# Four graph layers over one 4096 x 4096 adjacency: direct term and row sums of the first layer moved to its last stages, and its last turn moved behind the second layer's first pair

## The diff under test

The direct term leaves the stage that sweeps quarters 2 and 3 the second time and goes to the stage of the third sweep (`FIRST_AT` from `C_AT + 5` to `F_AT + 2`). `xT` is then loaded by two transfers into the room of `T1`, half the nodes on each half of the partitions, and the weight stands on both halves. Its PSUM banks are 0 and 1 in place of 4 and 5. The attention weights use banks 2 and 3. Fourteen visits of that stage lose row additions (one row on the eight of quarter 2, three on the two of quarter 3); the stages of the third sweep gain them: one row on the eight visits of quarter 2 and three on the last two of quarter 3. Products are copied before the codes of the visit ahead, where such a visit makes codes. Slots get new numbers by the time of their last use. The last turn, and its copies, stand behind the second layer's first pair, and the first pair's instructions wait for the last use of the room that they write, not for that turn.

```diff
...
         later = mask_low.bitcast(BF16).rearrange("p (j c) -> p j c", c=HALF)
-        xT_sb = signs_words[0:F, :]
+        xT_sb = work[:, 0:NB * F]
...
         TURN_QUARTERS = (0, 1, 2, 3, 3, 2, 1, 0, 0, 1, 2, 3)
-        TURN_BANKS = (0, 4, 0, 4, 0, 6, 4, 0, 6, 4, 0, 4)
+        TURN_BANKS = (0, 4, 0, 4, 0, 6, 4, 0, 6, 4, 0, 6)
...
         C_AT = len(visits)
-        visits += [Visit(2, g, (1,), chain=(0, g), rows=(1,)) for g in range(NS)]
-        visits[C_AT + 2:C_AT + 2] = [Visit(3, g, (1,), rows=(1, 2, 3)) for g in (6, 7)]
+        visits += [Visit(2, g, (1,), chain=(0, g)) for g in range(NS)]
+        visits[C_AT + 2:C_AT + 2] = [Visit(3, g, (1,)) for g in (6, 7)]
...
         G_AT = len(visits)
-        visits += [Visit(2, g, (2,), counts=(3, g), rows=(2, 3)) for g in range(NS)]
+        visits += [Visit(2, g, (2,), counts=(3, g), rows=(1, 2, 3)) for g in range(NS)]
         H_AT = len(visits)
-        visits += [Visit(3, g, (2,), chain=(3, g)) for g in range(NS)]
+        visits += [Visit(3, g, (2,), chain=(3, g), rows=() if g < 6 else (1, 2, 3)) for g in range(NS)]
         for v in visits[E_AT:F_AT]:
             v.late_count = True
         TURNS_AT = (NS, 2 * NS, B_AT, C_AT, C_AT + 4, D_AT, E_AT, None, F_AT + 2, G_AT, H_AT, None)
         COUNT_TURN_AT = (C_AT, E_AT, F_AT + 2, H_AT)
-        WEIGHTS_AT, ATT_AT, FIRST_AT = C_AT + 2, C_AT + 4, C_AT + 5
-        NORMS_AT = (F_AT + 3, G_AT + 1, H_AT + 1)
+        ATT_AT, FIRST_AT = C_AT + 4, F_AT + 2
+        NORMS_AT = (F_AT + 4, G_AT + 1, H_AT + 1)
...
                 signed_n += 1
+        place = {r: p for r, p in zip(sorted(range(RING0), key=lambda r: last_use[r]), (1, 5, 4, 3, 2, 0))}
+        for a in visits:
+            a.slot = place[a.slot]
+            a.room = ring[:, a.slot] if a.slot < RING else spare[:, a.slot - RING]
+        slot_after = [max(a.t for a in visits if a.slot == r) for r in range(RING0)]
         turns0 = 3 * NQ
-        slot_after = last_use[0:RING]
...
                 if n == 0:
-                    pe.wait_ge(xT_in, 16)
-                if n < 2:
-                    pe.wait_ge(first_read, 1)
-                else:
+                    pe.wait_ge(xT_in, 32)
+                    pe.wait_ge(turn_read, 8)
+                if n >= 2:
                     pe.wait_ge(first_read, 1 + 2 * (n - 1))
+                rows = slice(n // 2 * F, (n // 2 + 1) * F)
                 for c in range(8):
-                    b = n * 8 + c
-                    mm = nc.tensor.matmul(ps[:, 4 + n % 2, c * F:(c + 1) * F], xT_sb[:, b * P:(b + 1) * P], w_first[:],
+                    b = n % 2 * 8 + c
+                    mm = nc.tensor.matmul(ps[:, n % 2, c * F:(c + 1) * F], xT_sb[rows, b * P:(b + 1) * P], w_first[rows],
                                           start=True, stop=True)
                 mm.then_inc(first_ready, 1)
             def att_weights():
                 pe.wait_ge(weights_made, 2)
-                pe.wait_ge(turn_read, 4)
-                nc.tensor.matmul(ps[:, 5, 0:3 * F], gatWT_sb[:], winT_sb[:], start=True, stop=True).then_inc(
+                pe.wait_ge(counts_read, 1)
+                nc.tensor.matmul(ps[:, 2, 0:2], gatWT_sb[:], gat_a_sb[:], start=True, stop=True)
+                nc.tensor.matmul(ps[:, 3, 0:3 * F], gatWT_sb[:], winT_sb[:], start=True, stop=True).then_inc(
...
                         pe.wait_ge(counts_read, m)
+                        pe.wait_ge(first_read, 1)
...
                     pe.wait_ge(base_read, 2 * NQ)
-                if a.begins[i] and n == 6:
+                if a.begins[i] and n == 10:
...
                     pe.wait_ge(counts_copied, 2 * NQ)
                     turn_row_sums(0, NB - CB, 3, visits[H_AT - 1])
-            turn(LAST_TURN)
...
                             hidden(q - 1, 2 * (m - 11) + 1)
                         mask_products(q, m, r).then_inc(pair_used, 1)
+                    if q == 0 and m == 0:
+                        turn(LAST_TURN)
...
                     act.wait_ge(based, SLOTS)
-                    act.wait_ge(first_read, 9)
+                    act.wait_ge(first_read, 1)
...
             for a in visits:
-                if a.t in TURNS_AT:
+                if a.t in TURNS_AT and not visits[a.t - 1].chain:
                     copy_product(act, TURNS_AT.index(a.t))
                 if a.t and visits[a.t - 1].base and visits[a.t - 1].base[1] == NS - 1:
                     read_base(visits[a.t - 1].q)
                 if a.t in COUNT_TURN_AT:
                     m = COUNT_TURN_AT.index(a.t)
                     copy_counts(m, COUNT_QUARTERS[m])
-                if a.t == C_AT:
-                    act.wait_ge(based, SLOTS)
-                    act.wait_ge(counts_made, NS)
-                    act.dma_start(xT_sb, xT).then_inc(xT_in, 16)
...
                     copy_product(act, 7)
-                if a.t == len(visits) - 1:
-                    copy_product(act, LAST_TURN)
+                    for h in range(2):
+                        act.dma_start(xT_sb[h * F:(h + 1) * F, :], xT[:, h * (N // 2):(h + 1) * (N // 2)]).then_inc(xT_in, 16)
+                if a.chain and a.t + 1 in TURNS_AT:
+                    copy_product(act, TURNS_AT.index(a.t + 1))
...
                         act.wait_ge(diag_cut, m + 1)
-                    act.wait_ge(pair_used, q * PAIRS + m + 1)
+                    if q == 0 and m == 0:
+                        act.wait_ge(tile_multiplied, visits[slot_after[4]].multiplied)
+                    else:
+                        act.wait_ge(pair_used, q * PAIRS + m + 1)
                     nc.scalar.activation(negs[:, pair], ring[:, r, 2 * pair:2 * pair + 2, :], ACT.Relu,
                                          scale=-1.0).then_inc(negs_made, 1)
                     if m % 2 == 0:
                         act.wait_ge(negs_made, q * PAIRS + m + 1)
+                        if q == 0 and m == 0:
+                            act.wait_ge(tile_multiplied, visits[slot_after[3]].multiplied)
                         nc.scalar.activation(less[:, pair], negs[:, pair], ACT.Sign).then_inc(less_made, 1)
+                    if q == 0 and m == 0:
+                        copy_product(act, LAST_TURN)
...
                 dve.wait_ge(first_read, 2 * n + 2)
-                V.tensor_tensor(Y[:, blocks, :], ps[:, 4 + n % 2, :].rearrange("p (c f) -> p c f", f=F),
+                V.tensor_tensor(Y[:, blocks, :], ps[:, n % 2, :].rearrange("p (c f) -> p c f", f=F),
                                 Y[:, blocks, :], ALU.add).then_inc(first_read, 1)
                 firsts_read[0] = 2 * n + 3
...
                 if a.t == H_AT + 4:
                     read_row_sums(0, NB - CB, 3)
-            copy_product_dve(LAST_TURN)
...
                         mine = own_blocks(ring[:, r], s % 2, pair)
+                        if m == 0 and q == 0:
+                            dve.wait_ge(tile_multiplied, visits[slot_after[5]].multiplied)
...
                     if m % 2:
+                        if q == 0 and m == 1:
+                            dve.wait_ge(tile_multiplied, visits[-1].multiplied)
...
                         make_more(q, m, edges).then_inc(masks_made, 1)
+                    if q == 0 and m == 0:
+                        copy_product_dve(LAST_TURN)
                     if q == 0 and m == 2:
                         split(NQ - 2)
                     if q == 0 and m == 4:

...
```

More of the change, by code:

```diff
@@ L107, in adjacency_stack @@
         gatWT_sb = mid_w[0:F, 11 * F:13 * F]
-        w_first = mid_w[0:F, 13 * F:14 * F]
+        w_first = mid_w[:, 13 * F:14 * F]
         earlier = mid_w[:, 14 * F:15 * F].bitcast(BF16)
@@ L598, in adjacency_stack @@
             last_use[a.slot] = t
-            a.room = ring[:, a.slot] if a.slot < RING else spare[:, a.slot - RING]
             a.turns = [NQ * p + (a.q if p != 1 else NQ - 1 - a.q) for p in a.passes]
@@ L630, in slot1 @@
             return (q * NS + s + 1) % RING1
-        def turn_banks(n):
-            return 6 if n == LAST_TURN else TURN_BANKS[n]
         def loads(q, s):
@@ L867, in att_weights @@
                 pe.wait_ge(weights_made, 2)
-                pe.wait_ge(turn_read, 4)
-                nc.tensor.matmul(ps[:, 4, 0:2], gatWT_sb[:], gat_a_sb[:], start=True, stop=True)
-                nc.tensor.matmul(ps[:, 4, F:2 * F + 1], w3_pick[:], w3_words[0:F, :], start=True, stop=True)
-                nc.tensor.matmul(ps[0:F, 4, 3 * F:4 * F + 1], move_pick[:], w3_words[0:F, :], start=True, stop=True)
-                nc.tensor.matmul(ps[:, 5, 0:3 * F], gatWT_sb[:], winT_sb[:], start=True, stop=True).then_inc(
+                pe.wait_ge(counts_read, 1)
+                nc.tensor.matmul(ps[:, 2, 0:2], gatWT_sb[:], gat_a_sb[:], start=True, stop=True)
+                nc.tensor.matmul(ps[:, 2, F:2 * F + 1], w3_pick[:], w3_words[0:F, :], start=True, stop=True)
+                nc.tensor.matmul(ps[0:F, 2, 3 * F:4 * F + 1], move_pick[:], w3_words[0:F, :], start=True, stop=True)
```

(15 more changed lines are left out.)

## What the kernel has to compute

```python
# N = 4096 nodes, 64 features; adj is 4096 x 4096 in float32 (67 MB)
# layer 0: Chebyshev polynomial of the adjacency, K = 4
terms = [x, L @ x]
for _ in range(2, K):
    terms.append(2.0 * (L @ terms[-1]) - terms[-2])
x = _layernorm(x + einsum('kni,kio->no', stack(terms), weight))
# layer 1: gated graph attention; uses (adj > 0) and (adj < 0) of the off-diagonal, and its diagonal
# layer 2: a decayed sum over the last 100 neighbours of a row, by the running count (cumsum of adj != 0)
# layer 3: hyperbolic aggregation with adj / adj.sum(axis=1), so row sums of adj are needed
# every layer: x = _layernorm(x + layer(x, adj))
```

## The kernel as it stood

| | |
|---|---|
| measured time, median of 3 | 1478.4 us (1476.63 to 1480.22) |
| profiled execution | 1478.05 us, span 1476.3 us |
| busy, share of the span | PE 90%, DVE 82%, ACT 67%, POOL 15% |
| DMA queue of the tile loads (q1) | 320.88 MB, 59.4% of 16 engines |
| HBM read and written | 321.49 MB and 17.83 MB |

### One profiled run, no edit

The page is one execution under the profiler, slowest core; times in us unless marked ns, Lnnn a source line. Parts: engine busy times, 40 slices in busy tenths (PEclk is TensorE's granted clock), DMA queues, the critical chain, the costliest instruction groups (busy, mean ns, idle before and its releaser), DMA issues. The chain is left out here.

```text
span 1476.3 us, 18448 instructions
## 1 busy us (share of the span) xinstructions
PE 1330.1 (90%) x6874; PEld 592.6 (40%) x6874; DVE 1203.3 (82%) x1560; ACT 984.5 (67%) x919; POOL 222.7 (15%) x150
## 2 busy tenths in 40 slices
PE   5899998999899899999999999989987888888893
PEld 1233334333334354454544554544433433333342
DVE  5898989995865887877977977458688899899997
ACT  0001442894583678567577768677689899999985
POOL 1000000000000000000000001143133445444550
PEclk9999999999999999999999999999979999999995
DMA  9999979988999565544535533143633656556610
GB/s 361 409 409 410 370 264 377 411 346 318 413 410 412 212 234 193 189 147 177 193 134 187 193 138 105 61 148 134 215 114 115 213 158 227 178 166 215 217 54 29
DMA packets 134561, 341.56 MB, mean 231 GB/s; under 512 B 7877, under 2 KB 57481, under 8 KB 134281
## 3 DMA queue, kind: packets, MB, share of 16 engines
q1 hardware_dynamic: 118240, 320.88, 59.4%
q10 hardware_dynamic: 16232, 19.51, 3.9%
HBM read 321.49 MB, written 17.83 MB: 230 GB/s over the span
## 5 line engine op out<-in xcount | busy, mean ns | idle before, releaser
L1088 PE MATMUL ps<-ring,X 128*64 128x512 f32 x512 | 234.1, 605 | 15.4 <-DVE ring L2444 10.2
L1089 PE MATMUL ps<-work,X 128*64 128x512 f32 x512 | 234.2, 605 | 0.0
L844 POOL TENSOR_TENSOR ring<-ring,work 128x1024 f32<-128x1024 f32 x72 | 170.1, 2363 | 223.6 <-DVE work L2836 223.6
L1684 ACT ACTIVATE work<-ring 128x2048 f32<-128x2048 f32 x64 | 122.5, 1913 | 79.4 <-PE ps L1104 31.8
L821 POOL TENSOR_SCALAR work<-ring 128x1024 int16<-128x1024 uint8 x24 | 27.5, 1148 | 963.5 <-DMA ring<-codes 888.2
L951 PE MATMUL ps<-ring,work 128*64 128x512 f32 x704 | 162.6, 610 | 1.5 <-DVE Y L2102 1.5
L2444 DVE TENSOR_SCALAR ring<-ring 128x2048 f32<-128x2048 f32 x64 | 78.4, 1225 | 66.6 <-ACT work L1684 66.1
L1088 PEld LDWEIGHTS ps<-ring,X 128*64 128x64 f32 x512 | 67.1, 139 | 152.1 <-issue 141.8
L2124 DVE TENSOR_TENSOR work<-work,ring 128x1024 f32<-128x1024 f32 (+1 forms) x98 | 108.0, 1102 | 8.5 <-DMA ring<-in_adjT 6.6
L1493 ACT ACTIVATE work<-work,code_bias 128x2048 uint8<-128x2048 bf16 (+1 forms) x32 | 62.2, 1944 | 66.8 <-DVE work L2163 53.5
L1267 PE MATMUL ps<-work 64*128 64x512 f32 x288 | 88.6, 694 | 17.4 <-DVE work L2851 15.9
(11 more groups left out here) (387 smaller groups left out, 2708.1 us busy)
## 6 DMA issues: line engine op xcount, KB each, us to landing
ring<-in_adjT SPq DMA_DIRECT2D x86, 2048.0 KB, 11.3
work<-in_adjT SPq DMA_DIRECT2D x26, 2048.0 KB, 22.3
ring<-in_adjT SPq DMA_DIRECT2D x24, 1024.0 KB, 8.8
ring<-in_adjT SPq DMA_DIRECT2D x48, 512.0 KB, 3.8
ring<-codes SPq DMA_DIRECT2D x32, 512.0 KB, 3.8
ring<-in_adjT SPq DMA_DIRECT2D x64, 256.0 KB, 3.1
codes<-work ACTq DMA_DIRECT2D x32, 256.0 KB, 6.5
codes<-work ACTq DMA_DIRECT2D x64, 128.0 KB, 2.7
```

Of the source, the lines that this page charges most:

```text
L844: nc.gpsimd.tensor_tensor(u.edges[:, cols], u.edges[:, cols], u.angle[:, cols], ALU.mult).then_inc(weighted, 1)
L1088: nc.tensor.matmul(ps[0:F, h, :], rows, ring[:, r, 2 * (m % 2) + i, cols], start=start, stop=stop)
L1089: mm = nc.tensor.matmul(ps[F:P, h, :], rows, negs[:, m % 2, i, cols], start=start, stop=stop)
L1684: nc.scalar.activation(negs[:, pair], ring[:, r, 2 * pair:2 * pair + 2, :], ACT.Relu, scale=-1.0).then_inc(negs_made, 1)
```

## Expected

VectorE and the slots it holds were taken to bound the third stage. 7 us gained, 2 lost to xT and 2 to 2.5 at the end made about 3 us less, 1475.2 us, range 1470 to 1481.

## Timing with the edit

New time over old: 0.9966, so close to no change.

The changed kernel takes 1473.74 us (median of 14 runs, 1468.17 to 1476.87), the kernel before 1478.21 us beside it (14 runs, 1475.32 to 1480.85). The ratio is 0.9966, 95% interval 0.9955 to 0.9978, so it is faster by about 5 us. The traced execution of the changed kernel took 1476.87 us, span 1475.1 us, with a mean granted clock of 0.955; it is the slowest of its 14 runs. The same kernel was traced a second time with the experiments (1473.2 us, span 1471.5 us, clock 0.958), and both traces are used.

A forecast was written before the change was run, and what follows sets the result against it.

The forecast's parts named there:

- Step 1: First layer's third stage: taking out row additions (15.4 us), direct term and xT load gains 7 us by the fourth stage's end.
- Step 2: xT, 2.6 us at 405 GB/s, loaded ahead of the DMA-paced 380 to 480 us, costs 1.5 to 2.6 us.
- Step 3: Second layer's start: the last turn (2.05 us) moves from free TensorE time to behind the first pair, where TensorE bounds.
- The other half of the step: End of the first layer: three more row additions on each of the last two tiles may hold VectorE another 1 us.

## Afterwards

### Why the prediction was right, and which of its steps missed

The forecast was 1475.2 us in a range of 1470 to 1481, with a chance of 0.46 for faster and 0.40 for the same. Measured were 1473.74 us and a ratio of 0.9966 (0.9955 to 0.9978). The direction, the range and roughly the size were right, and so was the mechanism of the main gain. But several terms of the sum were mis-sized, and one source of the gain was none. That they came out near the measured time is in part luck.

**The main cause.** The kernel is faster because fourteen row additions left the first layer's third stage (the second sweep of quarters 2 and 3), in which VectorE was full and held the tile slots. They come from ten visits, one from each of eight and three from each of two. With these additions alone moved, and all else as before, the kernel took 1470.66 us, ratio 0.9939 (0.9916 to 0.9961), where the whole change has 0.9963 on the same chip. The turn at the end of the second sweep came at 345.4 us in place of 353.8. The granted clock and the share of DMA rose with it. In the kernel before TensorE was busy 6.93 of 10 us from 230 to 240 us and its clock fell. In the window 235:245 us the clock went from 0.66, between its two levels of 1.2 and 2.4 GHz, to 1.00, the higher one, and DMA from 0.81 to 1.03. The columns are the window, its length, busy us (and instructions) of TensorE, its weight loads, VectorE, ScalarE and GpSimd, then the granted clock, the share of DMA and GB/s. The window of the kernel before, then that of the rows alone:

```profile
235.00:245.00 10.00, 9.05 (x34) 4.45 (x35) 9.51 (x18) 2.75 (x2) 0.00 (x0) 0.66 0.81 302
```

```profile
235.00:245.00 10.00, 10.00 (x62) 5.50 (x60) 9.40 (x15) 5.32 (x3) 0.00 (x0) 1.00 1.03 413
```

The hole of DMA in this window is a wait for VectorE. In the kernel before, from 225 to 255 us, the queue of the tile loads waits for VectorE's running counts (`work`, L2163), which stand among the row additions, and the longest such wait is 10.9 us:

```profile
SPq L673 <- DVE work L2163: 23.1, 4, 10.9
```

It ends with the issue at 241.07 us. With the rows alone moved the issue comes at 235.15 us, still released by VectorE, and with the direct term alone moved at 241.14 us. The three kernels in this order:

```profile
241.07 4.40 SPq L680 DMA_DIRECT2D ring<-in_adjT  x2
```

```profile
235.15 3.44 SPq L680 DMA_DIRECT2D ring<-in_adjT  x2
```

```profile
241.14 0.37 SPq L679 DMA_DIRECT2D work<-in_adjT  x1
```

The rise of the clock is not the cause by itself. With the direct term alone moved, the clock in 235:245 us is 1.00 as well, but DMA stays at 0.79, and the fourth stage ends no earlier than before.

The additions cost little where they went. With the rows alone moved, the lead is 8.4 us at the end of the second sweep, 7.7 us at the last tile but one of the first layer and 6.8 us at the second layer's first matmul.

**Step 1, "7 us by the end of the fourth stage", was right in size and wrong in its parts.** The lead there is 6.8 us in the trace, and the stages up to 347 us kept it, as forecast. But the row additions were priced too low, at 1.1 us each and 15.4 us together. In the kernel before, the eight visits of quarter 2 make each of theirs as two halves of 0.69 us, and the other six take 1.22 us each, 18.3 us together (an estimate from these means). They stand from 203.8 to 258.3 us, so the stage also ran on behind the 250 us at which I put its end. And I counted the direct term among the sources of this gain. Moved alone, it gave none: 300.3 us against 299.9 us at the end of the fourth stage, though it was 7.9 us ahead at the end of the third. TensorE ran ahead of the others and then waited. From 245 to 265 us it was busy 8.89 of 20 us in that kernel, with VectorE busy 19.03 us and DMA at 1.02 and 1.03. Its two waits there are for VectorE's copy of the product (6.92 us) and for ScalarE (4.41 us):

```profile
257.03 3.78 PE L911 MATMUL ps<-early_w,turn_in 128*128 128x128 f32 x16 [6.92 <-DVE turn_in L2085]
265.22 1.04 PE L900 MATMUL ps<-work,ones 128*32 128x512 bf16 x8 [4.41 <-ACT work L1511]
```

The whole change shows the same on a smaller scale. It is 16.0 us ahead at the end of the third stage, 6.8 us at the end of the fourth, and TensorE is busy 3.76 of 10 us in between (250:260 us).

**Step 2, that xT is a load of 2.6 us which costs 1.5 to 2.6 us at its new place, with no price for the direct term's matmuls there, failed in two terms.** The load takes twice that time of the DMA engines, and the matmuls, which I gave no price there, cost time by the trace. In the view of DMA from 344 to 356 us the whole change has, on ScalarE's queue:

```profile
DMA packets 938, 3.85 MB, mean 321 GB/s; under 512 B 64, under 2 KB 64, under 8 KB 809
## 3 DMA queue, kind: packets, MB, share of 16 engines
q1 hardware_dynamic: 633, 2.53, 54.5%
q10 hardware_dynamic: 304, 1.31, 47.2%
```

With the rows alone moved, so that no xT is loaded there, the same view has:

```profile
q10 hardware_dynamic: 144, 0.26, 5.7%
```

The difference is 41.5% of 12 us, 5.0 us of all 16 engines, for 1.05 MB, or 210 GB/s where tiles come at 410. I had divided its size by the rate of the tile loads. But the engines' time is not what the kernel pays, since DMA has idle time at the new place too. The whole change without this load, in the same place (its second sweep ends 1.7 us earlier), has from 342.3 to 354.3 us:

```profile
DMA  9999969942129559989999999999997311000953
q1 hardware_dynamic: 766, 3.01, 68.5%
```

So with the load the tile loads lose 14.0% of 12 us there, 1.7 us, and by this estimate the other 3.3 of its 5.0 us fall into idle time. At its old place this load was free, because it lay in a hole of the tile loads: in 205:215 us DMA is at 0.82 with the rows alone moved and at 0.49 with the direct term alone moved, and tile loads don't fill the place. The kernel before, from 203 to 215 us, moves 1.14 MB on that queue beside 1.14 MB of tiles:

```profile
DMA packets 424, 2.31 MB, mean 193 GB/s; under 512 B 32, under 2 KB 32, under 8 KB 358
## 3 DMA queue, kind: packets, MB, share of 16 engines
q10 hardware_dynamic: 127, 1.14, 42.0%
q1 hardware_dynamic: 295, 1.14, 27.4%
```

The Trainium skill, "DMA: Bandwidth & Descriptors", section "Rules for kernel authors", says that two transfers to disjoint halves of the partitions share the same 16 engines and serialize, and advises one transfer to all 128 partitions. The trace agrees in that the two loads of half a megabyte, one on each half, take 5.0 us of the engines together, about the same as the one load on half the partitions took before (42.0% of 12 us, 5.0 us, a code store included). No run here has one such load to all partitions.

The direct term's matmuls stand between those of the visits, without a gap. The timeline of TensorE in the whole change:

```profile
364.61 2.86 PE L860 MATMUL ps<-mid_w,work 64*128 64x64 f32 x16
367.40 6.09 PE L951 MATMUL ps<-work 128*64 128x512 f32 x16
373.43 2.00 PE L860 MATMUL ps<-mid_w,work 64*128 64x64 f32 x16
375.35 3.65 PE L951 MATMUL ps<-work 128*64 128x512 f32 x16
```

and with the rows alone moved:

```profile
363.05 13.95 PE L951 MATMUL ps<-ring,work 128*64 128x512 f32 x64
376.83 7.04 PE L951 MATMUL ps<-work 128*64 128x512 f32 x32
```

The four groups of them are 2.86 + 3 x 2.00 = 8.9 us, and one visit beside them took 6.09 us in place of 3.65, in a stretch (367.4 to 373.5 us) with a granted clock of 0.59, right behind the first group. From the end of the second sweep to the tenth turn, where the third sweep comes to quarter 2, the kernel takes 56.7 us where it took 48.3. The tile loads, which run ahead, give most of that back by the last tiles, but not all: from the end of the second sweep to the last tile but one of the first layer it is 121.0 and 119.7 us in the two traces of the whole change, against 116.4 before and 117.0 with the rows alone moved. Without the load it is 119.3, without the products 117.6, in one trace each. By the traces, then, most of the loss is the products'. The times don't confirm it: the ratio is 0.9956 without the load, 0.9971 without the products and 0.9963 for the whole change, with intervals that overlap, so how the loss divides between the two stays open. What is clear is that the two together take away what the move of the direct term was to give: with the direct term alone moved the kernel took 1480.48 us, ratio 1.0006 (0.9987 to 1.0025), and its second layer began 3.3 us later than before.

**Step 3, "the last turn behind the first pair costs about 2 us", named a real cost and left out the gain beside it.** The turn does lengthen the first pair, which takes 5.68 us from its first mask matmul on where it takes 3.86 without it. But with the turn put back, the time from the last tile but one to the second layer's first matmul is 19.5 us, against 17.8 us in both traces of the whole change. What I left out is that the copy for this turn (0.69 us) and a wait for TensorE (1.02 us) then stand on VectorE ahead of the chain that the first pair waits for. So 1.8 us are paid and 1.7 us saved. The times can't tell a difference of this size: with the turn put back the kernel took 1475.36 us, ratio 0.9967 (0.9949 to 0.9985), against 1473.14 us and 0.9963 (0.9946 to 0.9981) for the whole change on the same chip. Those rows, with the turn put back:

```profile
479.56 0.69 DVE L2085 COPY turn_in<-ps 128x512 f32<-128x512 f32 x1 [1.02 <-PE ps L951]
480.17 0.34 DVE L2395 TENSOR_SCALAR stage_words<-work,not_first 128x512 bf16<-128x512 bf16 x1
```

The other half of the step, that three more row additions on the last two tiles hold VectorE up to 1 us, fits the traces. With the rows alone moved, the lead falls from 7.7 to 6.8 us between the last tile but one and the second layer's first matmul. In the whole change VectorE reached the second layer's first tile without the 1.30 us of waiting for it that it had before.

**How the parts add up.** Behind the end of the second sweep the forecast lost 4 to 4.5 us, 2 to xT and 2 to 2.5 at the end. The two traces of the whole change lose 4.9 and 3.6 us from there to the second layer's first matmul. Of this, 4.7 and 3.3 us stand ahead of the last tile but one, where mostly the direct term costs, and only 0.2 us behind it. (The turn's own cost, in the first pair, comes after that matmul.) So the sum was near, and its parts were not.

**What the traces don't account for.** At the start of the second layer's second quarter the whole change leads by 0.1 us in one trace and 2.5 us in the other, and the measured times differ by about 5 us. The traces of all kernels take between 671.6 and 675.5 us from the last of the transposes that open the second layer's fourth quarter (801.1 us in the kernel before) to the end, where the change touches nothing. The kernel before, with 675.2, is near the slow end of that. With the rows alone moved, the lead is 6.8 us at the second quarter, 4.0 us at the fourth and 6.0 us at the end. I have no cause for this part, and one trace of each kernel can't say whether it is more than scatter.

### What to carry to other kernels

Price a moved piece of work at both places, the matmuls as well as the load. A load that lies in a hole of the other loads costs nothing, so taking it out of a full stage gains nothing; here its old place was such a hole, and a part of its new one too. Take the engines' time of a transfer from the share that its own queue shows in the trace, not from its size at the rate of the large transfers, and then see how much of it displaces other loads: here 5.0 us of the engines, of which about 1.7 us displaced tile loads. When a stage is held by one engine, relief of another engine can show as a lead at the next milestone and be gone at the one after (7.9 us and then none, with the direct term alone moved); compare two milestones before counting it.

### What was unexpected in the hardware

- A load of 1 MB to half the partitions, or two of half a megabyte to one half each, takes 5.0 us of all 16 DMA engines, about 210 GB/s, where the 2 MB tile loads to all partitions move 410 GB/s. Where the two half loads run in the whole change, from about 346 to 351 us, the share of DMA reads 0.7 or more of full in slices of 0.3 us, mostly 0.9 or more, while it moves 164 to 253 GB/s. The packets of these loads are larger than those of the tiles (127 for 1.14 MB against 295, from 203 to 215 us, some packets of a code store among the 127), and no run here separates the number of partitions from the form of the packets.
- The time of one and the same kernel goes with TensorE's mean granted clock. The 14 runs of the changed kernel go from 1468.17 us at 0.964 to 1476.87 us at 0.955. This spread of 8.7 us is larger than the whole gain, and so the trace of a single run can't rank two such kernels by its span.
